# A six-part decoder on one core: two swaps in the order of TensorE's work in the first pass

## The edit

In slot one, on TensorE, `own_token(s)` is issued ahead of `weigh(e, 6)` and no longer behind it. In slot five, `hidden(a, 3)` is issued ahead of `weigh(b, 3)`. The lists of the other engines, the order of the PSUM ring and all operations stay the same.

```diff
@@ -1350,10 +1350,10 @@
                     turn_weights(e, 6, 1)
                 if b is not None:
                     queries(b, 0)
+                if s is not None:
+                    own_token(s)
                 if e is not None:
                     weigh(e, 6)
-                if s is not None:
-                    own_token(s)
                 if a is not None:
                     turn_outputs(a)
 
@@ -1441,10 +1441,10 @@
                     turn_weights(b, 3, 1)
                 if a is not None:
                     hidden(a, 2)
+                if a is not None:
+                    hidden(a, 3)
                 if b is not None:
                     weigh(b, 3)
-                if a is not None:
-                    hidden(a, 3)
                 if f is not None:
                     gates(f)
                 if s is not None:
```

## The computation

```python
def _L0_attn_ref(x, ...):                      # B, T, D = 16, 256, 256; H, dk = 16, 16
    h = rms_norm(x, ln1_w)
    xx = jnp.pad(h[:, :-1], ((0, 0), (1, 0), (0, 0))) - h
    # r, k, v, g, decay: products of h + xx * mu_* with their weights
    def step(S, inps):
        rt, kt, vt, dt = inps
        kv = kt[..., :, None] * vt[..., None, :]
        o = jnp.einsum('bhk,bhkv->bhv', rt, S + u[None, :, :, None] * kv)
        S = dt[..., None] * S + kv
        return (S, o)
    ...
    x = x + o @ Wo
    h2 = rms_norm(x, ln2_w)
    return x + jax.nn.gelu(h2 @ ffn_w1, approximate=False) @ ffn_w2      # 256 -> 1024 -> 256

def _L0_xattn_ref(x, context, ...):
    xn = _layernorm(x, ln_gamma, ln_beta)
    q = (xn @ w_q).reshape(B, SQ, 16, 64)
    k, v = jnp.split(context @ w_kv, 2, axis=-1)    # 16 heads of 64 each
    scores = jnp.einsum('bqhd,bkhd->bhqk', q * SCALE, k)
    attn = jax.nn.softmax(scores, axis=-1)
    out = jnp.einsum('bhqk,bkhd->bqhd', attn, v).reshape(B, SQ, INNER)
    return (out @ w_out + b_out) * jnp.tanh(gate[0])

x = x + _L0_attn_ref(_layernorm(x), ...)
x = x + _L0_xattn_ref(_layernorm(x), ctx_1024, ...)
x = x + _L0_ffn_ref(...)      # this and the three parts below: second pass
x = x + _L1_attn_ref(...)
x = x + _L1_xattn_ref(...)
x = x + _L1_ffn_ref(...)
```

## The kernel as it stood

| what | value |
| --- | --- |
| time, median of 3 runs | 2135.51 us (2133.96 to 2136.64) |
| the profiled execution's own time | 2139.39 us |
| its span | 2137.7 us |
| TensorE matmuls busy | 1841.4 us (86%) |
| VectorE busy | 1599.6 us (75%) |
| ScalarE busy | 1152.5 us (54%) |
| GpSimd busy | 451.2 us (21%) |
| mean granted TensorE clock | 0.929 of full speed |

### Profiler output for the unedited kernel

One profiled execution on the slowest core, in us unless ns is written; L12 is line 12 of the kernel. 1 busy time (PEld: TensorE's weight loads), 2 busy tenths in 40 slices (PEclk: granted clock), 3 DMA queues, 4 the chain that ended last, 5 costly groups with the idle time before them and its releaser, 6 DMA issues. The chain is left out here.

```text
span 2137.7 us, 32572 instructions
## 1 busy us (share of the span) xinstructions
PE 1841.4 (86%) x10172; PEld 1307.5 (61%) x10172; DVE 1599.6 (75%) x3107; ACT 1152.5 (54%) x2841; POOL 451.2 (21%) x324
## 2 busy tenths in 40 slices
PE   3589999999999999999999999989955657878885
PEld 2266777777777777777777777767632224555553
DVE  4988778787877878787787877853236957888886
ACT  1126666666656666666666656666744424334442
POOL 1122212131221212212131221111000013334332
PEclk8689999999999999999999999999976868888887
DMA  6422222222122221222212122200012100110000
GB/s 218 102 77 66 64 66 65 73 55 74 54 77 65 68 65 49 82 64 64 72 56 74 52 78 61 70 16 16 11 50 64 39 20 25 34 39 29 29 29 30
DMA packets 72125, 125.31 MB, mean 59 GB/s; under 512 B 5530, under 2 KB 52612, under 8 KB 71812
## 3 DMA queue, kind: packets, MB, share of 16 engines
q1 hardware_dynamic: 70628, 123.41, 20.3%
q10 hardware_dynamic: 1440, 1.18, 0.2%
HBM read 103.60 MB, written 16.78 MB: 56 GB/s over the span
## 5 line engine op out<-in xcount | busy, mean ns | idle before, releaser
L866 DVE TENSOR_TENSOR_SCAN a_state<-a_dT,a_state 128x256 f32<-128x256 f32 x512 | 351.9, 749 | 7.3 <-ACT a_dT L584 0.3
L466 POOL TENSOR_TENSOR a_rstd<-a_var,a_mhalf 128x2 f32<-128x2 f32 x80 | 111.0, 1388 | 867.0 <-DVE a_var L931 437.2
L634 ACT ACTIVATE a_ex<-a_S,a_nmax 128x256 f32<-128x256 f32 x512 | 238.3, 477 | 55.3 <-DVE a_nmax L942 53.6
L942 DVE TENSOR_REDUCE a_nmax<-a_S 128x2 f32<-128x512 f32 x256 | 162.8, 676 | 131.4 <-PE a_S L1286 131.4
L653 ACT ACTIVATE a_exT<-a_X 128x512 f32<-128x512 f32 x256 | 153.0, 598 | 193.2 <-PE a_X L1300 191.7
L643 ACT ACTIVATE a_ex<-a_ex,a_erec 128x256 f32<-128x256 f32 x512 | 217.1, 500 | 7.6 <-DVE a_erec L947 7.6
L1315 PE MATMUL a_V<-a_exT,a_xv 128*64 128x256 f32 x1024 | 144.1, 403 | 47.6 <-ACT a_exT L653 47.6
L858 DVE TENSOR_TENSOR a_state<-a_state,a_kT 128x1024 f32<-128x1024 f32 x128 | 162.9, 1272 | 14.3 <-DMA a_state<-v_scratch 14.2
L1300 PE MATMUL a_X<-a_ident,a_ex 128*128 128x128 f32 x1024 | 158.2, 278 | 11.1 <-ACT a_exT L653 9.0
L877 DVE TENSOR_TENSOR a_rS<-a_state,a_rT 128x1020 f32<-128x1020 f32 x128 | 155.5, 1215 | 5.7 <-DVE a_state L866 2.4
L1300 PEld LDWEIGHTS a_X<-a_ident,a_ex 128*128 128x128 f32 x1024 | 124.2, 142 | 50.7 <-issue 23.1
(11 more groups left out here) (296 smaller groups left out, 3620.4 us busy)
## 6 DMA issues: line engine op xcount, KB each, us to landing
a_state<-v_scratch SPq DMA_DIRECT2D x128, 512.0 KB
a_x<-in_x SPq DMA_DIRECT2D x16, 256.0 KB, 8.6
v_scratch<-a_vT SPq DMA_DIRECT2D x16, 256.0 KB, 2.3
a_xm<-in_x SPq DMA_DIRECT2D x16, 256.0 KB, 2.8
a_cx<-in_ctx SPq DMA_DIRECT2D x16, 256.0 KB, 2.9
a_xr<-a_xw SPq DMA_DIRECT2D x16, 256.0 KB, 2.4
x_scratch<-a_x SPq DMA_DIRECT2D x16, 256.0 KB, 5.9
y_scratch<-a_y SPq DMA_DIRECT2D x16, 256.0 KB, 2.2
```

The source lines that it names most:

```text
L634: ins = act.activation(ex[n % 4][:, t, :], s_bank[i][:, t * T:(t + 1) * T], ACT.Exp, bias=nmax[:, n, t:t + 1], accum_out=esum[:, n, t:t + 1])
L866: ins = dve.tensor_tensor_scan(state[u % 4][:, k, :], dT[:, u // NJ, :], state[u % 4][:, k, :], 0.0, ALU.mult, ALU.add)
L942: dve.tensor_reduce(nmax[:, 2 * p + i, :], s_bank[i][:].rearrange("p (t k) -> p t k", t=TT), AX, ALU.max, negate=True).then_inc(nmax_done. ...
```

## On the chip

New time over old: 0.9902, so faster.

| | before | after |
| --- | --- | --- |
| median | 2134.77 us (4 runs, 2133.96 to 2136.64) | 2115.51 us (4 runs, 2113.87 to 2116.28) |
| ratio after / before | | 0.9902, 95% interval 0.9886 to 0.9919 |
| profiled execution's own time | 2139.39 us | 2116.28 us |
| span | 2137.7 us | 2114.6 us |
| steady round (start to start of the cross-attention output product) | 91.69 us | 90.28 us |

What follows compares the result with a forecast made beforehand. TensorE was taken to set the pace in the first pass's steady rounds, busy 89.30 of 92.00 us. Gains of 8.9 and 7.6 us sum to 16.5, giving 2119.0 us; with 2 us taken off, 2121 us, between 2115 and 2130.

Steps and rivals of the forecast that it cites:

- The last feed-forward quarter fills the wait ahead of pair 3: Slot five: the quarter moves into TensorE's 0.59 us wait for ScalarE's copy of the turned weights; 15 rounds, 8.9 us.
- the end of the first Gelu: Slot five: the first quarter's Gelu ends about 1038.4, before TensorE reaches its bank at 1038.9, so the last quarter should not wait.
- the danger it named: Slot five: last quarter waits for its bank, weights' product 1.30 us later in 15 rounds; without slot-one gain 2155 us.
- The own-token product comes earlier and takes VectorE's wait out of the chain to pair 7: Slot one: product 1.08 us earlier, pair 7's 0.93 us wait falls by VectorE's 0.63 us in 12 rounds, 7.6 us.
- Two microseconds were taken off for waits that would reappear: Whole kernel: 2 us deducted from the 16.5 us sum for waits that reappear, though nothing following looked ready to take it back.
- A number that the forecast itself had given: Ahead of pair 7's maximum: VectorE waits 4.19 us for TensorE once a round, so nothing looked ready to take the gain back.

## Afterwards

### Why the forecast had the cause right and the size too small

The forecast was 2121 us, between 2115 and 2130, a gain of 14.5 us from 2135.51; the measured ratio of 0.9902 stands for 20.9 us and makes 2114.6 us of 2135.51, just below the range. The direction, both mechanisms and the places of the waits were right. What failed is the size, in two steps: the two waits were summed to 16.5 us at the idle time that the profile prints, where the rounds show 18.9 us, and 2 us were taken off for waits that did not reappear.

**The main cause.** TensorE sets the pace of the first pass, and the change filled two holes in it in each steady round: the wait ahead of pair 3's product of weights by values, and the wait ahead of pair 7's, which VectorE handed on. The round fell from 91.69 to 90.28 us. With the slot-five swap alone it fell to 91.03 us, with the slot-one swap alone to 90.94 us: 0.66 and 0.75 us, which add up to the whole 1.41. At 15 rounds of 0.66 and 12 of 0.75 that is 9.9 + 9.0 = 18.9 us. On one chip the change gave 20.9 us (17.3 to 24.3), on a second 0.9916 of 2137.2, or 18.0 us (14.5 to 21.2); the holes' sum lies inside both.

**The last feed-forward quarter fills the wait ahead of pair 3: right, but sized at 0.59 us.** It did not wait for its PSUM bank, as the forecast had argued from the end of the first Gelu, and the danger it named (a quarter held up by the Gelu's table load) did not come true. But the 0.59 us was the idle time that the record gives, and the hole costs more than that. The ends of matmuls are modelled: a run of 8 matmuls is recorded as busy for 1.89 us, but where nothing waits the next operation starts earlier. The timeline of before shows by how much: 1.82 or 1.83 us after the start when a product of weights by values follows (here those of pairs 2 and 4, which wait for nothing), 1.73 us when a transposition follows:

```profile
1027.54 1.89 PE L1145 MATMUL a_D<-a_mixed,a_wv 128*128 128x256 f32 x8
1029.36 1.08 PE L1315 MATMUL a_V<-a_exT,a_xv 128*64 128x256 f32 x8
...
1034.87 1.89 PE L1145 MATMUL a_D<-a_hzT,a_w 128*128 128x256 f32 x8
1036.60 0.60 PE L1300 MATMUL a_X<-a_ident,a_ex 128*128 128x128 f32 x4
...
1054.13 1.89 PE L1145 MATMUL a_D<-a_cxT,a_wkv 128*128 128x256 f32 x8
1055.96 1.08 PE L1315 MATMUL a_V<-a_exT,a_xv 128*64 128x256 f32 x8
```

The third quarter started at 1037.04 and the product of weights by values of pair 3, which waited, at 1039.52: 2.48 us where 1.82 would have done, a hole of 0.66 us, as much as the round lost with this swap alone. After the change the third and fourth quarters and the same product start within 3.55 us (1026.80 to 1030.35), which is 1.73 and 1.82: nothing is left of the hole. The Trainium skill (TensorE: Matmul & The Clock Gate, Step-by-step: what each phase is for) says that the draining of one matmul overlaps the filling of the next. The trace fits this, though its ends are modelled: the next operation starts 0.16 us before the recorded end, a product of weights by values 0.07 us before it.

**The own-token product comes earlier and takes VectorE's wait out of the chain to pair 7: right, but sized at 0.63 us.** Here too the record's idle time is short of what the wait cost. This is the reciprocal ahead of the own token in the timeline of before:

```profile
1076.94 0.17 DVE L947 RECIPROCAL a_erec<-a_esum 128x4 f32<-128x4 f32 x1
```

From there the own token started after 0.80 us before (1076.94 to 1077.74) and after 0.09 us now (1066.04 to 1066.13), since VectorE's recorded times overlap as well: 0.71 us, with 0.04 more behind it. The wait ahead of pair 7 fell from 0.93 to 0.18 us, that is by 0.75, and the round by the same 0.75. That VectorE's wait is the cause was shown from the other side: with TensorE's order as before and VectorE taking the front's statistics first, the wait fell to 0.29 us, the round to 91.07 us and the time to 0.9964 of before, against 0.9967 with the own-token product moved.

**Two microseconds were taken off for waits that would reappear: wrong.** None did. With one swap alone, the other's wait stood at its old 0.59 or 0.93 us, and the waits ahead of pairs 0, 1 and 5 are what they were. A number that the forecast itself had given fits this: VectorE waits 4.19 us for TensorE once a round, ahead of the maximum of pair 7, before and after alike, so it has room to follow a faster TensorE. The line of before, then that of after:

```profile
1070.11 1.29 DVE L942 TENSOR_REDUCE a_nmax<-a_S 128x2 f32<-128x512 f32 x2 [4.19 <-PE a_S L1286]
```

```profile
1059.21 1.29 DVE L942 TENSOR_REDUCE a_nmax<-a_S 128x2 f32<-128x512 f32 x2 [4.19 <-PE a_S L1286]
```

So 16.5 us should have been 18.9, and the deduction of 2 us should not have been made; together that is 4.4 of the 6.4 us between the forecast gain and the measured one. The other 2.0 us are within the interval.

**What stays open.** TensorE's granted clock in the last rounds of the pass differs between the traces, and the two profiled executions, 23.1 us apart, show more than the timed gain: the last stage, the same instructions in both, took 55.48 us at a clock of 0.82 before and 50.83 us at 0.94 after. Whether the swaps in the last rounds make the high clock likelier is not settled. The swaps in the end rounds alone took 4.1 us off (2.1 to 6.0), where their three waits are worth 2.0, and the slot-five swap alone 14.1 us (10.7 to 17.8), where its waits are worth 9.9; the whole change on a second chip gave no more than the waits are worth. Such an effect, if there is one, is a few microseconds. One piece of the end rounds is the order and not the clock: the last round but one took 75.71 or 75.72 us in the four traces without the slot-five swap there and 74.86 or 74.87 us in the four with it, at a granted clock of 1.00 in all eight.

### What to carry to other kernels

Size a hole on a pipelined engine by starts: the time from the start of the operation ahead of it to the start of the one that waited, less the same distance between two such operations where nothing waits. The pair has to be the same: behind 8 matmuls the distance was 1.73 us ahead of a transposition and 1.82 us ahead of a product of weights by values. Here that gave 0.66 and 0.71 us where the idle column gave 0.59 and 0.63. An engine that is not the bottleneck can still own a wait of the one that is: follow the chain from the bottleneck's wait back until an engine is found waiting, and bring forward what it waits for, or give it other work first. And before taking something off for waits that come back, look whether the other engines wait for the bottleneck somewhere in the same round. Here VectorE did, for longer than the whole gain of a round, and the gain was kept.

### What the runs showed of the hardware

Behind one and the same pause the granted clock of TensorE fell in some traces and not in others. In the first round behind the full ones, TensorE pauses 2.31 or 2.32 us ahead of a product of weights by values in all eight traces. Its line in the timeline of before, then in that of after:

```profile
1427.23 1.97 PE L1315 MATMUL a_V<-a_exT,a_xv 128*64 128x256 f32 x8 [2.31 <-ACT a_exT L653]
```

```profile
1411.45 1.08 PE L1315 MATMUL a_V<-a_exT,a_xv 128*64 128x256 f32 x8 [2.31 <-ACT a_exT L653]
```

In before the matmuls behind the pause ran at half the clock (0.50 from 1428 to 1432 us, the lower of the two levels, 1.2 GHz); in after the clock stayed at 1.00. The windows view of before, behind that pause (granted clock third from the end):

```profile
1428.00:1432.00 4.00, 4.00 (x22) 1.88 (x20) 0.18 (x2) 2.84 (x8) 0.00 (x0) 0.50 0.38 131
```

The windows view of after, over the end of its pause and behind it:

```profile
1410.00:1414.00 4.00, 2.55 (x24) 1.42 (x26) 2.41 (x5) 3.73 (x13) 0.00 (x0) 1.00 0.43 124
```

The clock fell there in five of the eight traces and stayed in three. The order of TensorE's products in that round does not decide it alone: the kernel with the swaps in the end rounds only has the order of after there, and its clock fell (0.57 from 1428 to 1432 us, where its pause ends at 1427.27).

The seven executions with the slot-one swap alone spread from 2123.97 to 2134.27 us, at mean granted clocks of 0.934 down to 0.925: 10.3 us without any change of the program. Only the fastest of them was traced, so where they differ is not on record. A single pair of executions can therefore be off by several microseconds, while the steady rounds of one trace agree to within 0.07 us.
